# Graph layer and mixture-of-experts in one kernel: tokens gathered through an inverse list instead of scattered, and the second bias added with the experts' results

**Trace summary.** The page is one execution under the profiler, slowest core; times in us unless marked ns, Lnnn a source line. Parts: engine busy times, 40 slices in busy tenths (PEclk is TensorE's granted clock), DMA queues, the critical chain, the costliest instruction groups (busy, mean ns, idle before and its releaser), DMA issues.

```text
span 2278.8 us, 34474 instructions
## 1 busy us (share of the span) xinstructions
PE 1773.6 (78%) x11016; PEld 1296.8 (57%) x11016; DVE 1083.0 (48%) x2149; ACT 778.0 (34%) x1462; POOL 1247.4 (55%) x1231
## 2 busy tenths in 40 slices
PE   5996898898989888889898886830189999999500
PEld 3553565565656656566565554820069989999400
DVE  4462566565656666666565654180021111111288
ACT  3442434343343434334344344400013434444200
POOL 3545777777777777777777770037722222222210
PEclk9998999999999999999999997555559999999755
DMA  9546878787787887888878782013314253565465
GB/s 259 155 137 199 249 235 247 234 247 241 237 248 233 241 248 234 244 243 248 244 237 247 230 224 37 1 63 95 94 41 158 71 177 124 184 231 168 125 155 122
DMA packets 195841, 421.91 MB, mean 185 GB/s; under 512 B 33535, under 2 KB 101563, under 8 KB 195643
## 3 DMA queue, kind: packets, MB, share of 16 engines
q0 software_dynamic: 82576, 264.29, 39.1%
q1 hardware_dynamic: 81077, 97.20, 14.3%
q10 hardware_dynamic: 32118, 59.54, 9.3%
HBM read 348.39 MB, written 75.72 MB: 186 GB/s over the span
## 4 chain that ended last, share of the span: by engine, by line
PE 34%; POOL 29%; issue 14%; DMA 13%; DVE 7%; ACT 1%; SPq 1%; POOLq 0%; DVEq 0%; ACTq 0%
POOL mem L803 24%; PE psum L1142 8%; DMA mem<-sv_table,idx 8%; PE psum L1153 8%; PE psum L992 5%; POOL expert_in L855 4%; PE psum L914 2%; PE psum L953 2%; DMA mem<-results 2%; PE psum L1092 2%; PE psum L1122 2%; DMA mem<-in_w 2%; PE psum L948 1%; PE psum L916 1%; PE psum L1131 1%
## 5 line engine op out<-in xcount | busy, mean ns | idle before, releaser
L803 POOL DMA_INDIRECT mem<-sv_table,idx x848 | 909.8, 1073 | 263.7 <-issue 253.9
L992 PE MATMUL psum<-mem 128*120 128x264 f32 x1696 | 437.2, 404 | 1.4 <-DVE mem L1659 1.4
L1259 ACT ACTIVATE mem<-psum 128x1024 f32<-128x1024 f32 x212 | 217.1, 1024 | 546.6 <-PE psum L953 546.0
L992 PEld LDWEIGHTS psum<-mem 128*120 128x120 f32 x1696 | 312.5, 194 | 60.5 <-issue 1.8
L953 PE MATMUL psum<-ident,mem 128*128 128x128 f32 x1696 | 237.5, 285 | 134.8 <-DMA mem<-sv_table,idx 134.6
L948 PE MATMUL psum<-mem 120*128 120x512 bf16 x1272 | 313.5, 382 | 14.2 <-DVE mem L1613 14.2
L953 PEld LDWEIGHTS psum<-ident,mem 128*128 128x128 f32 x1696 | 199.9, 146 | 204.8 <-DMA mem<-sv_table,idx 183.6
L862 POOL DMA_INDIRECT results<-mem,result_row x114 | 110.9, 973 | 362.6 <-DVE mem L2067 342.2
L1649 DVE TENSOR_TENSOR mem<-mem,psum 128x1024 f32<-128x1024 f32 x212 | 244.6, 1216 | 1.8
L1142 PE MATMUL psum<-mem 128*128 128x128 f32 x1824 | 225.5, 277 | 4.1 <-DMA mem<-in_w 3.9
L2067 DVE COPY mem<-psum 128x256 f32<-128x256 f32 x114 | 48.6, 426 | 370.9 <-PE psum L1153 370.9
(11 more groups left out here) (235 smaller groups left out, 1892.0 us busy)
## 6 DMA issues: line engine op xcount, KB each, us to landing
mem<-in_w SPq DMA_DIRECT2D x78, 512.0 KB, 4.9
mem<-rel_rows ACTq DMA_DIRECT2D x53, 480.0 KB, 6.4
mem<-expert_in SPq DMA_DIRECT2D x114, 128.5 KB, 2.1
expert_in<-mem ACTq DMA_DIRECT2D x52, 276.5 KB, 7.5
mem<-sv_table,idx POOLq DMA_INDIRECT x848, 4.0
sv_table<-mem SPq DMA_DIRECT2D x53, 240.0 KB, 2.5
mem<-results POOLq DMA_DIRECT2D x12, 840.0 KB, 10.6
d_table<-mem SPq DMA_DIRECT2D x53, 180.0 KB, 2.1
```

The source lines that it names most:

```text
L803: pool.indirect_dma_start(ring[b][:, j, 0:2 * D], None, sv_table, bass.IndirectOffsetOnAxis(idx[b][:, j:j + 1], 0)).then_inc(gathered[b][c ...
L992: ins = pe.matmul(acc_bank[0:TP, 0:ACC], onehot[:, j, :], ring[b][:, j, D:SLOT], start=(j == 0), stop=(j == TC - 1))
L1259: act.activation(ring[b][:, c * J:(c + 1) * J, 0:D].rearrange("p j (k e) -> p j k e", k=KB), zT[c % 2].rearrange("p k (j e) -> p j k e", j ...
```

**Starting point.**

- median of 3 runs: 2275.55 us (2272.8 to 2277.74)
- the profiled execution, own time: 2280.7 us
- its span in the trace: 2278.8 us
- mean granted TensorE clock: 0.883
- TensorE, VectorE, ScalarE, GpSimd busy: 78%, 48%, 34%, 55%
- mean DMA rate: 185 GB/s

**Reference program.**

```python
def _L0_ffn_ref(x, gate_w, gate_b, w1, b1, w2, b2, gamma, beta):   # x: 6250 x 256
    E, K = 16, 2                                                   # w1: 16 x 256 x 512, w2: 16 x 512 x 256
    gate_logits = x @ gate_w + gate_b
    topk_vals, topk_idx = jax.lax.top_k(gate_logits, K)
    topk_w = jax.nn.softmax(topk_vals, axis=-1)
    h = jax.nn.relu(jnp.einsum('bsh,ehf->bsef', x, w1) + b1)
    expert_out = jnp.einsum('bsef,efh->bseh', h, w2) + b2
    sel = jnp.take_along_axis(expert_out, topk_idx[:, :, :, None], axis=2)
    moe = jnp.sum(topk_w[..., None] * sel, axis=2)
    y = x + moe
    mu = jnp.mean(y, axis=-1, keepdims=True)
    var = jnp.var(y, axis=-1, keepdims=True)
    return (y - mu) / jnp.sqrt(var + EPS) * gamma + beta

x = x + _L0_gnn_ref(_layernorm(x), ..., src, dst)
x = x + _L0_ffn_ref(_layernorm(x)[None], ...)[0]
```

**Patch.** The token scatter, the zeros, the 257th column and the product with `b2` go. The place of each choice is split in a tile number (place >> 7) and a row (place & 127). For each of the 106 columns GpSimd makes a one-hot of the row (120 x 128, bf16), VectorE two one-hots of the tile (120 x 114), one times the column's number, one times the partition, and TensorE adds their product up in one PSUM bank: that is the inverse list, the choice that each place holds. From it VectorE makes `result_rows` and `token_rows`. The normalized rows are stored in `y_table` by plain transfers while the gate is computed, and GpSimd gathers each expert tile from there by an indirect transfer, four tiles ahead in a ring of six. `b2` of the expert comes as a row spread over 128 partitions, loaded with the weights, and is added when the result is taken out of PSUM. VectorE's addition of `beta` to `node_x` now stands behind the making of the list.

```diff
-            pool.wait_ge(zeros_stored, 16 * TT)
-            for h in range(2):
-                for c, (a, z) in enumerate(y_batches):
-                    if h:
-                        pool.wait_ge(second_rows, c + 1)
-                    for t in range(a, z):
-                        s = h * TT + t
-                        n = TP if t < TT - 1 else TLAST
-                        pool.indirect_dma_start(expert_in, bass.IndirectOffsetOnAxis(slot[0:n, s:s + 1], 0),
-                                                node_rows[0:n, t, :], None).then_inc((first_sent, tokens_sent)[h][c >= 4], 16)
...
+            def mark_rows(c):
+                a, z = inverse_batches[c]
+                if c >= 3:
+                    pool.wait_ge(inverted, c - 2)
+                for s in range(a, z):
+                    ins = pool.tensor_scalar(one_row[c % 3][0:TP, s - a, :], iota_f[0:TP, :], slot_f[0:TP, 0, s:s + 1], None, ALU.is_equal)
+                ins.then_inc(one_rows_ready, 1)
             pool.wait_ge(slot_ready, 1)
+            for c in range(len(inverse_batches)):
+                mark_rows(c)
+            pool.wait_ge(rows_known, 1)
+            pool.wait_ge(y_stored, 16 * len(y_batches))
+            def take_tokens(i):
+                if i >= TKB:
+                    pool.wait_ge(tok_turned, i - TKB + 1)
+                pool.sem_inc(pool_turn, 1)
+                pool.indirect_dma_start(tok[i % TKB], None, y_table,
+                                        bass.IndirectOffsetOnAxis(token_rows[:, i:i + 1], 0)).then_inc(tok_loaded[i % TKB], 16)
...
+            for i in range(TKB - 2):
+                take_tokens(i)
+            for i in range(MT):
+                if i + TKB - 2 < MT:
+                    take_tokens(i + TKB - 2)
+                send_results(i)
...
-            for c, (a, z) in enumerate(y_batches):
-                if c:
-                    pe.wait_ge(share_kept, c)
-                for t in range(a, z):
-                    ins = pe.transpose(psum[0:NE, (t - a) * P:(t - a) * P + TP], share[0:TP, t, :], ident[0:TP, 0:TP])
-                ins.then_inc(share_turned, 1)
-                pe.wait_ge(share_kept, c + 1)
-                if c:
-                    pe.wait_ge(base_ready, c)
-                for t in range(a, z):
-                    ins = pe.matmul(b2_ps[0:TP, (t - a) * D:(t - a + 1) * D], share_t[:, (t - a) * TP:(t - a + 1) * TP], b2_sb, start=True, stop=True)
-                ins.then_inc(b2_ready, 1)
+            for c, (a, z) in enumerate(inverse_batches):
+                pe.wait_ge(one_rows_ready, c + 1)
+                pe.wait_ge(one_tiles_ready, c + 1)
+                for s in range(a, z):
+                    n = TP if s % TT < TT - 1 else TLAST
+                    ins = pe.matmul(bank[7][:, 0:2 * MT], one_row[c % 3][0:n, s - a, :],
+                                    one_tile[c % 3][0:n, s - a, :, :].rearrange("p k i -> p (k i)"), start=(s == 0), stop=(s == S2 - 1))
+                ins.then_inc(inverted, 1)
...
+            def mark_places(c):
+                a, z = inverse_batches[c]
+                if c >= 3:
+                    dve.wait_ge(inverted, c - 2)
+                for s in range(a, z):
+                    to = one_tile[c % 3]
+                    dve.tensor_scalar(to[0:TP, s - a, 0, :], iota_bf[0:TP, 0:MT], slot_f[0:TP, 1, s:s + 1], float(RB // TP + s),
+                                      ALU.is_equal, ALU.mult)
+                    ins = dve.tensor_scalar(to[0:TP, s - a, 1, :], iota_bf[0:TP, 0:MT], slot_f[0:TP, 1, s:s + 1], iota_p[0:TP, 0:1],
+                                            ALU.is_equal, ALU.mult)
+                ins.then_inc(one_tiles_ready, 1)
+            for c in range(len(inverse_batches)):
+                mark_places(c)
+            dve.wait_ge(inverted, len(inverse_batches))
...
+            dve.drain().then_inc(rows_known, 1)
             link2(dve.tensor_tensor(node_x[0:TP, :, :], node_x[0:TP, :, :],
                                     beta_sb[0:TP, :].unsqueeze(1).to_broadcast([TP, TT, D]), ALU.add))
...
-                dve.tensor_copy(eout[b], bank[4 + turns(2)[0]][:, 0:D]).then_inc(eout_ready, 1)
+                dve.tensor_tensor(eout[b], bank[4 + turns(2)[0]][:, 0:D], b2_row[turns(WR)[0]], ALU.add).then_inc(eout_ready, 1)
...
+            for c, (a, z) in enumerate(y_batches):
+                sp.wait_ge(y_ready, c + 1)
+                sp.dma_start(y_table[a * TP:z * TP, :].rearrange("(t p) d -> p t d", p=TP),
+                             node_h[0:TP, a:z, :]).then_inc(y_stored, 16)
...
                     sp.dma_start(w2_sb[w].unsqueeze(1), w2[bass.ds(e, 1), :, :].rearrange("a (k p) f -> p a k f", p=P)).then_inc(w2_loaded[w], 16)
+                    sp.dma_start(b2_row[w], b2[bass.ds(e, 1), :].to_broadcast([P, D])).then_inc(w2_loaded[w], 16)
-            for c in range(2):
-                sp.wait_ge(tokens_sent[c], 16 * half_tiles[c])
-                sp.dma_start(tok[b], expert_in[bass.ds(i * P, P), :]).then_inc(tok_loaded[b], 16)
...
-                act.dma_start(zero_rows[:, bass.ds(i * ZC, n)], zeros[:, 0:n]).then_inc(zeros_stored, 16)
```

More of the change, by code:

```diff
@@ L72, in build_gnn_moe @@
     SB = 6
-    half_tiles = (4 * YB, TT - 4 * YB)
+    RB = TP * (-(-MT * P // TP))
+    TKB = 6
+    IB = 6
+    inverse_batches = [(a, min(a + IB, S2)) for a in range(0, S2, IB)]
     y_batches = [(a, min(a + YB, TT)) for a in range(0, TT, YB)]
@@ L94, in build_gnn_moe @@
         lane_tails = dram("lane_tails", [P + 1, REC])
-        expert_in = dram("expert_in", [MT * P, D + 1])
-        results = dram("results", [MT * P + S2 * TP, D])
+        y_table = dram("y_table", [TT * TP, D])
+        results = dram("results", [RB + S2 * TP, D])
         node_x = sb("node_x", [P, TT, D])
@@ L108, in at_mem @@
             return v if len(shape) == 1 else v.rearrange("p (a b) -> p a b", a=shape[0])
-        node_rows = at_mem(0, TT, D + 1)
-        node_h = node_rows[:, :, 0:D]
-        AR = TT * (D + 1)
+        node_h = at_mem(0, TT, D)
+        AR = TT * D
         def part(at, *shape):
@@ L142, in build_gnn_moe @@
         o += D
-        ZC = -(-MT * (D + 1) // TT)
+        ZC = HALO
         zeros = at_mem(o, ZC)
@@ L278, in build_gnn_moe @@
         spare_row = sb("spare_row", [P, MT])
-        result_row = [sb(f"result_row{w}", [P, 1], I32) for w in range(2 * ER)]
+        result_rows = sb("result_rows", [P, MT], I32)
+        token_rows = sb("token_rows", [P, MT], I32)
         slot = sb("slot", [P, S2], I32)
+        slot_tile = sb("slot_tile", [P, S2], I32)
         tile_expert = sb("tile_expert", [P, MT], I32)
@@ L330, in build_gnn_moe @@
         restart = routing(W)
+        ones_at = q0
         chosen_bf = routing(W // 2).bitcast(BF16)
         logits = routing(TT * NE).rearrange("p (t e) -> p t e", t=TT)
-        share = routing(TT * NE).rearrange("p (t e) -> p t e", t=TT)
+        yT = routing(YB * D)
+        assert 3 * IB * (P + 2 * MT) // 2 <= W // 2 + TT * NE + YB * D
+        one_row = [part(ones_at + b * IB * P // 2, IB * P // 2).bitcast(BF16).rearrange("p (s r) -> p s r", s=IB) for b in range(3)]
+        one_tile = [part(ones_at + 3 * IB * P // 2 + b * IB * MT, IB * MT).bitcast(BF16)
+                    .rearrange("p (s k i) -> p s k i", s=IB, k=2) for b in range(3)]
+        slot_f = routing(2 * S2).rearrange("p (k s) -> p k s", k=2)
+        list_f = routing(2 * MT).rearrange("p (k i) -> p k i", k=2)
         top8 = routing(8 * TT).rearrange("p (t e) -> p t e", t=TT)
@@ L339, in build_gnn_moe @@
         e_hot = routing(MT)[0:NE, :]
-        yT = routing(YB * D)
-        share_t = routing(YB * TP)[0:NE, :]
         b1_sb = routing(F)[0:NE, :]
-        b2_sb = routing(D)[0:NE, :]
         yT_ps = psum[:, 0:YB * D]
-        b2_ps = psum[:, 1024:1024 + YB * D]
         w1_sb = [part(KB * F * b, KB * F).rearrange("p (k f) -> p k f", k=KB) for b in range(WR)]
         w2_sb = [part(KB * F * WR + FB * D * b, FB * D).rearrange("p (k f) -> p k f", k=FB) for b in range(WR)]
-        tok = [routing(D + 1) for b in range(2)]
+        b2_row = [part((KB * F + FB * D) * WR + b * D, D) for b in range(WR)]
+        tok = [routing(D) for b in range(TKB)]
         tokT = [routing(D).rearrange("p (k c) -> p k c", k=KB) for b in range(2)]
@@ L353, in build_gnn_moe @@
         eout = [routing(D) for b in range(ER)]
-        assert KB * F * WR + FB * D * WR <= 5 * W
+        assert (KB * F + FB * D + D) * WR <= 5 * W and AR + q0 <= MEM
         got = [[part(3584 * b + 1792 * k, TB, D) for k in range(2)] for b in range(GR)]
@@ L471, in build_gnn_moe @@
         routing_done = sem("routing_done")
-        first_sent = [sem(f"first_sent{c}") for c in range(2)]
-        second_rows = sem("second_rows")
-        tokens_sent = [sem(f"tokens_sent{c}") for c in range(2)]
+        y_stored = sem("y_stored")
+        one_rows_ready = sem("one_rows_ready")
+        one_tiles_ready = sem("one_tiles_ready")
+        inverted = sem("inverted")
```

(85 more changed lines are left out.)

25 lines of the change are left out of this document (3 added, 22 removed).

**After the run.** Faster: a run takes 3.4% less time than it did.

The kernel takes 2201.2 us (median, 2198.5 to 2204.4) against 2276.6 us before on the same chip: 0.966 of it, 95% interval 0.9637 to 0.9683, about 75 us less. The forecast was 2163 us, with a range up to 2195.

What follows compares the result with a forecast made beforehand. Between routing and experts the scatter was taken to hold the kernel, with TensorE nearly idle for 185.5 us. 2275.5 - 115 (experts earlier) + 3 (clock) = 2163 us, 8 times in 10 between 2138 and 2195 us.

Steps and rivals of the forecast that it cites:

- the main gain: Between routing and experts: list and gathers in place of scatters and bias product start the experts some 115 us earlier.
- the price of GpSimd's one-hots: Between routing and experts: GpSimd makes 106 at 0.3 to 0.4 us, 32 to 42 us, beside VectorE's.
- The term for VectorE: Between routing and experts: VectorE makes 212 one-hots at say 0.2 us each, 42 us.
- the loop keeps its length: Expert loop: a second indirect transfer per tile, 1.3 us with issue, fits in GpSimd's 342 idle us; length unchanged.
- The addition of beta blocks the first gather: After the list: VectorE's 14.3 us addition starts with GpSimd's first gather, expected to take 14.68 us instead of 1.
- The strongest case on the other side: Expert loop: gathers hold up TensorE 1.1 us more on each of 114 tiles, ending at 2288 us; chance of slower 0.03.
- Leaving out 14 MB of zeros in the edge stage: Edge stage, paced by GpSimd's issues: dropping the zeros gains a few us at most.
- a clock that has to rise again: A term of the sum: 3 us added to the kernel's time for the clock's rise.

Runs made afterwards that it cites:

- the one with shared one-hots: The changed kernel with one of six row one-hots of each batch (17 of 106) made by VectorE in place of GpSimd: 2193.8 us, 0.9604 of before.

**Why the prediction was wrong: the direction and the main gain held, two terms did not.**

**What made the kernel faster.** The experts start 95.5 us earlier: 90.3 us after the slots are known in place of 185.8. Before, 106 scatters at 1.29 us each (one of them 14.7 us) and behind them the product with the second bias filled that time. The bias product alone is worth 30 us of it: with nothing changed in the kernel before but the second bias, which was loaded with the weights and added with the results, the first expert layer came 155.7 us after the slots. The other 65.5 us, by subtraction, come from the list and the gathers in place of the scatters. The expert loop gave 22.2 us back, the last stage took 5.6 us less, and the medians differ by 75 us.

**Step that failed: the price of GpSimd's one-hots.** The prediction took 0.3 to 0.4 us for each of 106, from another GpSimd operation of 128 x 128 elements that took 0.295 us, and so 32 to 42 us in all, hidden beside VectorE's 42 us. They took 0.65 us each, 66.5 us in all, and were last: the list was known at 1587.8 us, not at 1568, and the experts started at 1606.7, not at 1587.5 us. With 17 of the 106 moved to VectorE the first layer came 6.8 us earlier, though VectorE had more to do. The term for VectorE was nearly right: it starts an operation every 0.21 us (a pair in 0.41 us), 44.4 us for its 212 without its 7.6 us of waits for free buffers. It would have been done at about 1571 us, against GpSimd's 1585.1, so by this estimate 14 of the 20 us are GpSimd's; the rest are VectorE's later start (1526.8 us, forecast 1524), its pace, and the 2.7 us from the last one-hot to the list, for which the forecast had about 2. Some hindrance between the two engines is there but small: GpSimd made 76 in 46.9 us while VectorE made its own, 0.62 us each, and the last 9 in 5.21 us, 0.58 us each.

**Step that failed: the loop keeps its length.** The prediction read from TensorE's 4 us of waits and GpSimd's 342 idle us that there was room for what the change puts into the loop. Those are sums over 435 us. The loop runs at 3.74 us a tile with the DMA engines busy to about a quarter (0.22 from 1660 to 1730 us), and at an expert's change 3 MB of weights have to come in three tiles; in such a stretch the DMA share was already 1.03 before (6 us from 1853 us on), that is, the DMA engines were full. What is added there is paid. The bias part is enough for all of it: put alone into the kernel before, with tokens still scattered and no gather, it made the loop 24.7 us longer (460.0 against 435.3 us). It has two halves, 36 loads of a bias row and a later release of the `w2` loads, which wait until a result is out of PSUM and not only for TensorE; in the kernel before the two were not tried apart. In the changed kernel the 36 loads of a bias row, spread over 128 partitions, 128 KB each, made up 10.8 us (loop of 446.7 us with the loads left out, against 457.4). The prediction had no term for them at all. What was left then were waits for tokens, and the lead of the gathers bears on them. They are issued "four tiles ahead" in GpSimd's program, but behind the scatter of a result that comes late, so between expert changes a tile is turned only 4.7 us after its gather was issued, which takes 2.8 us to land; while weights are loaded one took 6.6 us, and TensorE waited 1.3 us for it. With bias loads left out and gathers six tiles ahead the loop took 437.9 us, nearly the 435.3 of before; against the same kernel with four tiles that is 8.8 us less, some 3 of them a drop of the clock in the other trace. With the bias loads left in, the longer lead gave only 2.7 us: the wait moved from the tokens to the weights. So the shares depend on what else is in the loop and do not add up to separate prices. With the bias loads left out, releasing `w2` as early as before took 5.3 us off the loop, again with some 3 of the clock, and the total could not be told apart. Each of these loops is read from one trace. That crowding at expert changes is the cause is shown; how it splits between bias loads, late `w2` loads and gathers is not settled.

Either of the two misses alone would have left the time below 2195 us, the upper end of the forecast's range; together they put it 6 us above.

**What held.** The addition of beta blocks the first gather: 14.44 us where the next takes 0.95, as before a scatter under the same operation took 14.68. So the first tokens came 17 us after the list, forecast 19. The Trainium skill, page "SBUF — State Buffer", section "Who interferes with whom", says that a VectorE instruction with two SBUF inputs contends with a GpSimd instruction that reads SBUF; these two rows agree with it, and so do two one-hots of GpSimd that ran beside a VectorE compare of two operands (128 x 912) and took 1.27 and 1.55 us in place of 0.60. No run here took the addition away, so the gain of moving it is read from the rows alone. The Trainium skill says in the section "SBUF: two separate sides" of the same page that the loser of the shared ports fully blocks. GpSimd's one-hots, slowed from 0.58 to 0.62 us beside VectorE's stream of short one-hots (one tensor read, and columns of scalars), show a much milder effect, and what such a short operation costs goes by that measurement.

**Smaller points.** The strongest case on the other side, GpSimd unable to keep up with two indirect transfers per tile, did not come: between expert changes the tile still takes 3.74 us. Leaving out 14 MB of zeros in the edge stage shows no gain: the slots were known at 1516.7 us before and 1516.5 us after. They were known between 1512 and 1521 us in the variants with gathers, whose edge stage is the same, so a gain of a few us could hide. The 3 us that the forecast added for a clock that has to rise again were not paid: the first two layers took 3.62 and 2.41 us in both kernels. The last stage is 5.6 us shorter (135.5 against 141.0 us); all runs with gathers have 135 to 137 us and the kernel before with the bias part alone has 139.3. Why was not tested.

The sum redone with what was measured: 2276.6 - 95.5 + 22.2 - 5.6 = 2197.7 us, beside a median of 2201.2.

**What to carry to other kernels.**

Price a new operation on GpSimd only by the same operation with the same operands; a neighbour of the same shape can be off by a factor of two, and what was meant to hide beside VectorE then sets the end. Read a loop's room at its tightest stretch, here where a new expert's weights come in, not from idle sums over the loop: in this kernel even a 128 KB load beside 1 MB was paid there. A lead counted in program order is worth only the time that its queue leaves it; look at how long before its use a transfer is really issued.

**What the runs showed of the hardware.**

- A compare with a per-partition scalar on GpSimd (120 x 128, float32 to bf16) took 0.58 us alone; VectorE started one like it (120 x 114, bf16) every 0.2 us. GpSimd's select of 128 x 128 took 0.295 us.
- An indirect transfer issued by GpSimd under a VectorE addition of 13568 elements per partition (14.29 us) took 14.43 or 14.44 us in place of 0.95, in the trace after and in all five variants of it. A compare of 0.60 us took up to 1.55 us beside a VectorE compare of two operands of 128 x 912 elements (1.14 us).
- 36 loads of one 1 KB row spread over 128 partitions, beside 72 loads of 512 KB, took a median of 5.8 us to land; the large loads took 5.4 us with them and 5.0 without.
- After TensorE had waited 1.3 to 2.9 us at an expert's change, the granted clock sometimes fell to half, 1.2 in place of 2.4 GHz (a first layer of 2.7 to 3.75 us in place of 1.95). In the loop before, with 5 waits of at most 1.6 us, it never fell; in the changed kernel and in the one with shared one-hots it fell twice, in three other runs once, in two never.
